# Last unit of a cross-attention kernel: four probability places and a new order on all engines

**Trace summary.** The page is one execution under the profiler, slowest core; times in us unless marked ns, Lnnn a source line. Parts: engine busy times, 40 slices in busy tenths (PEclk is TensorE's granted clock), DMA queues, the critical chain, the costliest instruction groups (busy, mean ns, idle before and its releaser), DMA issues.

```text
span 498.2 us, 10967 instructions
## 1 busy us (share of the span) xinstructions
PE 473.5 (95%) x3460; PEld 444.3 (89%) x3460; DVE 347.9 (70%) x746; ACT 290.6 (58%) x586; POOL 286.8 (58%) x249
## 2 busy tenths in 40 slices
PE   6999989999999999999999999999999999997787
PEld 5485676999999999999999999999999999997687
DVE  0445357877878686969595968778686859696773
ACT  1322377838576575848494838476665748474730
POOL 2282394756658493838474757667483938472521
PEclk9989999999999999999999999999999999999799
DMA  8996275566566656565665656665666666645324
GB/s 243 357 302 176 78 207 149 142 157 182 153 184 165 165 168 164 161 159 173 163 180 140 193 150 181 161 185 152 166 179 160 164 148 171 167 123 146 109 51 142
DMA packets 34826, 83.65 MB, mean 168 GB/s; under 512 B 4874, under 2 KB 20974, under 8 KB 34038
## 3 DMA queue, kind: packets, MB, share of 16 engines
q1 hardware_dynamic: 34806, 83.40, 60.7%
HBM read 30.68 MB, written 9.44 MB: 81 GB/s over the span
## 4 chain that ended last, share of the span: by engine, by line
PE 70%; DMA 10%; DVE 6%; SPq 4%; ACT 4%; issue 3%; POOL 2%; DVEq 0%; ACTq 0%; POOLq 0%
PE q_bank L521 22%; PE o_bank L671 20%; PE v_bank L581 10%; PE q_bank L540 6%; PE s_bank L569 5%; DMA raw_q<-in_wq_rest 3%; DMA q_pack<-rows 2%; PE o_bank L605 2%; DVE o_raw L1196 2%; DMA o_all<-o_raw 2%; DMA rows<-o_raw 1%; SPq L362 1%; PE v_bank L796 1%; PE s_bank L810 1%; PE o_bank L810 1%
## 5 line engine op out<-in xcount | busy, mean ns | idle before, releaser
L891 POOL TENSOR_TENSOR p_lo<-p_raw,p_hi 128x512 fp32r<-128x512 f32 x128 | 164.3, 1294 | 142.8 <-ACT p_hi L1017 140.5
L521 PE MATMUL q_bank<-x_hi,wq_hi 128*117 128x256 f32 (+1 forms) x400 | 114.2, 288 | 0.8 <-DVE wq_lo L1386 0.5
L1026 ACT COPY o_raw<-v_bank 46x512 f32<-46x512 f32 x128 | 72.8, 580 | 64.6 <-PE v_bank L581 62.0
L521 PE MATMUL q_bank<-x_hi,wq_lo 128*117 128x256 f32 (+1 forms) x400 | 109.5, 282 | 0.0
L1196 DVE TENSOR_TENSOR o_raw<-v_bank,o_raw 36x512 f32<-36x512 f32 x128 | 88.6, 693 | 17.5 <-ACT o_raw L1026 14.0
L1183 DVE TENSOR_REDUCE neg_max<-q_bank 128x3 f32<-128x360 f32 (+1 forms) x160 | 88.5, 553 | 12.4 <-PE q_bank L540 8.2
L671 PE MATMUL o_bank<-wo_hi,ot_hi 128*128 128x288 f32 x300 | 90.4, 301 | 0.6 <-DVE ot_hi L1263 0.6
L521 PE MATMUL q_bank<-x_lo,wq_hi 128*117 128x256 f32 (+1 forms) x320 | 90.4, 282 | 0.0
L671 PE MATMUL o_bank<-wo_lo,ot_hi 128*128 128x288 f32 x300 | 86.6, 294 | 0.0
L1016 ACT ACTIVATE p_raw<-s_bank 128x512 f32<-128x512 f32 x128 | 76.5, 598 | 12.2 <-PE s_bank L569 8.0
L581 PE MATMUL v_bank<-p_hi,v_st 128*100 128x256 f32 x256 | 69.2, 292 | 8.0 <-POOL p_lo L891 4.7
(11 more groups left out here) (154 smaller groups left out, 873.5 us busy)
## 6 DMA issues: line engine op xcount, KB each, us to landing
q_pack<-q_hi SPq DMA_DIRECT2D x48, 360.0 KB
x_raw<-in_xt SPq DMA_DIRECT2D x16, 640.0 KB, 6.8
resid<-in_x SPq DMA_DIRECT2D x16, 576.0 KB, 4.7
q_pack<-q_lo SPq DMA_DIRECT2D x48, 180.0 KB
out<-resid SPq DMA_DIRECT2D x15, 576.0 KB, 5.4
o_all<-o_raw SPq DMA_DIRECT2D x64, 128.0 KB, 2.6
o_all<-o_raw SPq DMA_DIRECT2D x48, 64.0 KB
raw_a<-in_wk SPq DMA_DIRECT2D x4, 288.0 KB, 5.2
```

Source lines behind the costliest of these rows:

```text
L521: mm = pe.matmul(bank[0:m, 0:TOK], w[0:k, kk, at:at + m], x[0:k, kk, :], start=(n == 0), stop=(n == len(terms) - 1))
L891: nc.gpsimd.tensor_tensor(p_lo[:, k % RING], p_raw[:, k % RING], p_hi[:, k % RING], ALU.subtract).then_inc(plo_rdy, 1)
L1026: nc.scalar.copy(o_raw[:, 2 * k:2 * k + 2, :], v_bank[k % 2][0:KEPT]).then_inc(kept, 1)
```

**Old kernel.**

- median of 3 runs: 503.53 us
- profiled execution: its own time: 499.96 us
- profiled execution: span: 498.2 us
- TensorE matmul busy: 473.5 us (95%)
- DVE busy: 347.9 us (70%)
- ACT busy: 290.6 us (58%)
- POOL busy: 286.8 us (58%)
- last unit in the profile: scores 0 at 457.5 us, end at 498.2 us

**Reference program.**

```python
# x: (2, 2048, 576), context: (2, 128, 576), 16 heads of 36, float32
enc, vip = context[:, :120], context[:, 120:]
q = heads(x @ Wq.T)
out     = softmax(q @ heads(enc @ Wk.T).T / 6)     @ heads(enc @ Wv.T)
vip_out = softmax(q @ heads(vip @ Wk_vip.T).T / 6) @ heads(vip @ Wv_vip.T)
return out @ Wo.T + vip_out @ Wo_vip.T + x
```

**Patch.** In the last unit alone, pairs 2 and 3 (modulo 4) of the probabilities lie in the buffers of x, which no query projection needs any more: raw and low parts in `x_raw`, high parts in `x_hi`. TensorE makes scores 0 to 3 before values 0. ACT gets an order of its own, in which the old unit's high heads 0 and 1 stand before keeps 2 and 3, and exponentials 6 and 7 together behind them. POOL makes the old unit's low heads 0 and 1, which DVE made. On DVE the reciprocal of the early heads stands before addition 5.

```diff
@@ -147,7 +147,9 @@
         pick = sb("pick", [P, KC + BATCHES, P], F32R)
         ident = sb("ident", [P, P])
 
-        x_raw = sb("x_raw", [P, KC, TOK])
+        at_x = room([P, KC, TOK])
+        x_raw = over("x_raw", at_x, [P, KC, TOK])
+        p_more = over("p_more", at_x, [P, KC, TOK], F32R)
         x_hi = sb("x_hi", [P, KC, TOK], F32R)
         x_lo = sb("x_lo", [P, FULL, TOK], F32R)
         q_hi = sb("q_hi", [WIDE, CHUNKS, TOK], F32R)
@@ -303,6 +305,14 @@
 
         def is_end(j, b):
             return isinstance(j, int) and (j, b) == END
+
+        def ring(j, b):
+            return 2 * RING if is_end(j, b) else RING
+
+        def probs(p, more, j, b, k):
+
+            k %= ring(j, b)
+            return p[:, k] if k < RING else more[:, 1 + 2 * (k - RING):3 + 2 * (k - RING), :]
 
 
         @block.sync
@@ -577,8 +587,8 @@
                 pe.wait_ge(plo_rdy, PAIRS * u + k + 1)
                 for a in range(2):
                     h = 2 * k + a
-                    for p in (p_hi, p_lo):
-                        mm = pe.matmul(v_bank[k % 2][0:VC, a, :], v_st[:, b, h, :], p[:, k % RING, a, :],
+                    for p, more in ((p_hi, x_hi), (p_lo, p_more)):
+                        mm = pe.matmul(v_bank[k % 2][0:VC, a, :], v_st[:, b, h, :], probs(p, more, j, b, k)[:, a, :],
                                        start=(p is p_hi), stop=(p is p_lo))
                 mm.then_inc(pv_ps, 1)
 
@@ -691,22 +701,22 @@
                 if not more:
                     scores(j, b, 0)
                     scores(j, b, 1)
+                    scores(j, b, 2)
+                    scores(j, b, 3)
                     values(j, b, 0)
-                    scores(j, b, 2)
+                    scores(j, b, 4)
                     values(j, b, 1)
-                    scores(j, b, 3)
                     last_spread(0)
                     last_spread(1)
+                    scores(j, b, 5)
                     values(j, b, 2)
                     last_spread(2)
-                    scores(j, b, 4)
+                    scores(j, b, 6)
                     values(j, b, 3)
-                    scores(j, b, 5)
+                    scores(j, b, 7)
                     values(j, b, 4)
-                    scores(j, b, 6)
                     last_output(0, 0)
                     values(j, b, 5)
-                    scores(j, b, 7)
                     last_output(0, 1)
                     values(j, b, 6)
                     last_output(1, 0)
@@ -888,7 +898,8 @@
 
                 u = BATCHES * j + b
                 pool.wait_ge(phi_rdy, PAIRS * u + k + 1)
-                nc.gpsimd.tensor_tensor(p_lo[:, k % RING], p_raw[:, k % RING], p_hi[:, k % RING], ALU.subtract).then_inc(plo_rdy, 1)
+                nc.gpsimd.tensor_tensor(probs(p_lo, p_more, j, b, k), probs(p_raw, x_raw, j, b, k), probs(p_hi, x_hi, j, b, k),
+                                        ALU.subtract).then_inc(plo_rdy, 1)
 
             def low_heads(j, b, i):
 
@@ -967,6 +978,9 @@
                 first_split(4)
                 next_split(0)
                 low_probs(j, b, 5)
+                if not more:
+                    last_low(0)
+                    last_low(1)
                 low_probs(j, b, 6)
                 next_split(1)
                 next_split(2)
@@ -1012,9 +1026,10 @@
 
                 u = BATCHES * j + b
                 act.wait_ge(s_ps, PAIRS * u + k + 1)
-                reach(act, pv_ps, PAIRS * u + k + 1 - RING)
-                nc.scalar.activation(p_raw[:, k % RING], s_bank[k % 2][:], ACT.Exp, scale=SCALE)
-                nc.scalar.activation(p_hi[:, k % RING], s_bank[k % 2][:], ACT.Exp, scale=SCALE).then_inc(phi_rdy, 1)
+                if not RING <= k < ring(j, b):
+                    reach(act, pv_ps, PAIRS * u + k + 1 - ring(j, b) if k >= RING else PAIRS * u + k + 1 - RING)
+                nc.scalar.activation(probs(p_raw, x_raw, j, b, k), s_bank[k % 2][:], ACT.Exp, scale=SCALE)
+                nc.scalar.activation(probs(p_hi, x_hi, j, b, k), s_bank[k % 2][:], ACT.Exp, scale=SCALE).then_inc(phi_rdy, 1)
 
             def keep(j, b, k):
 
@@ -1086,6 +1101,29 @@
                 def first_split(c):
                     if not before:
                         split_wo(c)
+
+                if not more:
+                    old = last_unit(j, b)
+                    for k in range(4):
+                        exponentials(j, b, k)
+                    split_inverse(*old)
+                    exponentials(j, b, 4)
+                    keep(j, b, 0)
+                    exponentials(j, b, 5)
+                    keep(j, b, 1)
+                    high_heads(*old, 0)
+                    high_heads(*old, 1)
+                    keep(j, b, 2)
+                    keep(j, b, 3)
+                    high_heads(*old, 2)
+                    exponentials(j, b, 6)
+                    exponentials(j, b, 7)
+                    keep(j, b, 4)
+                    keep(j, b, 5)
+                    early_inverse()
+                    keep(j, b, 6)
+                    keep(j, b, 7)
+                    return
 
                 next_queries(0)
                 exponentials(j, b, 0)
@@ -1093,12 +1131,10 @@
                 exponentials(j, b, 1)
                 first_split(1)
                 next_queries(1)
-                if before and more:
+                if before:
                     split_inverse(*last_unit(j, b))
                 next_queries(2)
                 exponentials(j, b, 2)
-                if not more:
-                    split_inverse(*last_unit(j, b))
                 first_split(2)
                 keep(j, b, 0)
                 exponentials(j, b, 3)
@@ -1125,8 +1161,6 @@
                     split_max(nj, nb)
                 first_weights(0, 1)
                 keep(j, b, 6)
-                if not more:
-                    early_inverse()
                 first_weights(1, 0)
                 keep(j, b, 7)
                 first_weights(1, 1)
@@ -1305,21 +1339,19 @@
                     normalise(*old, 1)
                     add_low(j, b, 1)
                     normalise(*old, 2)
-                    low_heads(*old, 0)
                     add_low(j, b, 2)
-                    low_heads(*old, 1)
+                    add_low(j, b, 3)
+                    low_heads(*old, 2)
                     low_tails(*old)
-                    low_heads(*old, 2)
-                    add_low(j, b, 3)
                     add_low(j, b, 4)
+                    early_invert()
                     add_low(j, b, 5)
-                    early_invert()
+                    early_low_inverse()
                     output(*old, 0, 0)
                     add_low(j, b, 6)
-                    early_low_inverse()
+                    early_normalise()
                     add_low(j, b, 7)
                     output(*old, 0, 1)
-                    early_normalise()
                     output(*old, 1, 0)
                     return
 
```

**Estimate beforehand.** In the last unit TensorE waits for exponentials, POOL's low parts and DVE's additions, with DVE the limit after the change. Values 7 1.8 us sooner plus about 1 us of gap, less 0.2 us contention, gave 500.9 us, range 499.0 to 503.2.

**Effect.** The kernel now needs 0.64% less time.

The kernel after takes 500.37 us (median), the kernel before 503.32 us in the same comparison. The ratio is 0.9936, 95% interval 0.9918 to 0.9954: faster by about 3.2 us (2.3 to 4.1). The profiled execution of after took 500.11 us.

A forecast was written before the change was run, and what follows sets the result against it.

The forecast's parts named there:

- values 7 (the values products of the last pair) come 1.8 us sooner: Last unit, TensorE: values 7 at about 475.2, 1.8 us sooner, with the last low part at 471.6 instead of 475.61.
- DVE is then the limit: Last unit, DVE: the 1.74 us reciprocal moves ahead of the addition values 7 need, so DVE sets their start.
- About 1 us closes of the gap of 1.16 us: TensorE before the early heads' first products: about 1 us of the 1.16 us wait goes, as the reciprocal starts sooner.
- The two terms of the sum: Last unit: values 7 coming 1.8 us sooner, plus about 1 us saved of the wait before the early heads' products.
- POOL takes two subtractions of 0.68 us off DVE: Last unit: DVE gives two subtractions of 0.68 us to POOL; part of the forecast for values 7, 1.8 us sooner.
- 0.2 us taken off for port contention between POOL and DVE: Last unit, POOL and DVE: port contention was expected to cost 0.2 us of the about 2.8 us gain.
- the tail is fixed: Kernel end: residual store 2.81 us, next residual load 3.81 us in the same tile, and last additions stay unchanged.
- The sum: Whole kernel: about 2.8 us gained, less 0.2 us for port contention, landing near 500.9 us.
- both large terms: Last unit: values 7 1.8 us sooner, and about 1 us of the wait before the early heads' products saved.
- the small one: POOL and DVE in the last unit: the 0.2 us deducted from the gain for port contention.
- The strongest way to the other side: TensorE stays at clock 0.66 through the first output products, additions slip: about 504.8 us; chance of slower overall 0.11.

**Why the prediction was right.**

**Main cause.** The kernel became 0.64% faster (about 3.2 us) by two parts that need each other. First, four places for probabilities let TensorE make scores, and ACT exponentials, ahead of the values; second, DVE's new order makes the steps of the early heads (the last unit's first 8, finished ahead of the rest) and addition 3 ahead of work that can wait. With the places and the lists of TensorE and ACT alone the ratio was 0.9978 (0.9961 to 0.9995), with the early steps alone moved ahead in the kernel before 1.0012 (0.9978 to 1.0046, no effect to be seen), with the places, these lists and DVE's new order, but not POOL's, 0.9931 (0.9891 to 0.9970). In single profiles of the last unit, from its first scores (scores 0) to the old unit's last addition, these took 29.69, 28.99 and 27.57 us, against 29.73 us before and 27.51 us with the full change. That both parts are needed is shown by the timed runs. By what path the second works is open in part: of the 2.12 us between 29.69 and 27.57 us, 1.4 us lie between the values products of pairs 4 and 5, where the first of these profiles was at half clock.

**The forecast that values 7 (the values products of the last pair) come 1.8 us sooner, since the last low part comes sooner.** The size was right, 0.3 us too large; the reason was right in part. Counted from scores 0, the last low part ends 3.4 us sooner (15.9 us, 475.77 - 459.85, against 19.4 us, 476.89 - 457.53), where I had 4.0, and exponentials 4 start 4.9 us sooner, where I had 5. Values 7 start 1.49 us sooner (18.02 against 19.51 us). But before, TensorE started the last output product ahead of values 7 at 476.61 us and values 7 at 477.04 us, so the low part held them up by 0.3 us at most. What had made them late were waits for DVE's additions, 1.42 us ahead of values 4 and 0.95 us ahead of values 5. They are gone, and values 5 start 2.33 us sooner (13.37 against 15.70 us); the earlier low parts are what lets values 6 and 7 keep most of that.

**DVE is then the limit, because its reciprocal moves ahead of the addition that values 7 need.** Right. TensorE waits 0.57 us for that addition. With the reciprocal put back behind it, values 7 started at 17.02 us, 1.0 us sooner, of which about 0.8 us arise where the reciprocal stands, and the total did not change measurably (0.9945 against 0.9936).

**About 1 us closes of the gap of 1.16 us before the first products of the early heads, since the reciprocal starts sooner.** The mechanism held, its size was too large. The gap is 0.65 us, and from values 7 to the early products it is 4.90 us instead of 5.63 us: 0.73 us. The kernel before with the early order alone shows the same fall to 4.87 us. With the reciprocal back behind the addition it was 5.55 us, so the sooner reciprocal is what shortens this part. But that is no gain of its own: what it gives here it takes ahead of values 7, and with it behind, the early products came even sooner, at 22.57 us after scores 0 instead of 22.92 us. The two terms of the sum are not independent.

**POOL takes two subtractions of 0.68 us off DVE.** I counted this as relief, and it is worth nothing that can be measured: with them back on DVE the ratio was 0.9931 against 0.9936. Moved to POOL in the old order, without the scores ahead, they made the kernel slower by 0.47%: POOL reached them late, the first output product waited 1.49 us for them, and in the profile the half clock lasted longer too.

**0.2 us taken off for port contention between POOL and DVE.** No run isolates this term, and the profiles point the other way. Two DVE subtractions that overlapped POOL's took 1.31 and 1.41 us before; the same two took 0.69 and 0.42 us after.

**Behind the old unit's last addition the tail is fixed.** Right: 10.94 us in both profiles, with the store (2.81 us) and the load of the residual into the same tile (3.87 us) in it.

**The sum.** I had 2.6 us and 500.9 us; the profiles show 2.22 us (1.49 + 0.73), the timed runs 3.2 us (2.3 to 4.1) and 500.37 us. That the sum came out so close is partly luck: both large terms were too large, the small one had the wrong sign, and the timed gain is larger than what the profiles show. Why it is larger is left open; there is one profile of each, and the stretches of nearly equal kernels differ by several tenths.

**The strongest way to the other side**, that TensorE stays at half clock and additions slip, happened in part: the granted clock was 0.64, 0.50 and 0.83 in the three windows from 460 to 475, against 0.66, 0.66 and 1.00 before. In the full change it cost little: with 28 extra products in the gaps the clock stayed at 1.00 and the stretch was 0.83 us shorter, without a gain that the timed runs could show (0.9946). With the places and the lists of TensorE and ACT alone it reached the first output products, as I had feared, and the time from values 4 to values 5 was 1.4 us longer than in a profile at full clock.

**What to carry to other kernels.**

More buffers need a producer's order that fills them: in the old list every scores product already stood behind the values that free its place. (This is read from the lists; no run has the places without the order.) When a chain of several engines is pulled forward, look at who stands in front of its next step on each in-order engine; with the places and the lists of TensorE and ACT alone, the step stood behind two additions on DVE, and one of these behind a copy on ACT. Look for the waits that make a stage late ahead of the step that you aim at: the last low part was to come 4 us sooner, but it had held up values 7 by 0.3 us at most. Before a difference between two profiles is put down to an order, compare their clocks: here 1.4 of 2.12 us lay in a part that one of them ran at half clock. And measure a changed stage from its own start: two spans that were equal (498.2 and 498.3 us) hid 2.22 us.

**What the runs showed of the hardware.**

The same DVE subtraction of 32 x 256 (the low part of the old inverse) takes 0.41 us as a rule and took 1.31 us in the last unit before, where it overlapped a subtraction of POOL from 462.73 to 464.00 us and ended at 464.27 us, just behind it. The Trainium skill, page "SBUF — State Buffer", section "SBUF: two separate sides", says that DVE with two SBUF inputs and GpSimd take turns on one port pair, each holding it for its whole instruction; by that rule the trace agrees. After the change POOL ran five subtractions in a row (461.52 to 467.91 us), yet the DVE one was done after 0.69 us (464.85 to 465.54), and the two of POOL's that it fell into took 2.69 us instead of 2.50 us: back-to-back work on POOL did not shut DVE out.

A matmul of 256 columns follows the last one after 0.21 us at the low clock (values 1 of after, 464.36 and 464.57 us) and after 0.11 to 0.12 us at the full one (values 4, 471.80 and 471.91 us). The Trainium skill, page "TensorE: Matmul & The Clock Gate", section "Wait — 56ns, not 53.3ns?", gives N columns over 1.2 GHz and over 2.4 GHz plus 2.5 ns; by that rule the trace agrees. What I had not expected is how unevenly the low level lasts for nearly the same lists: in the windows 465 to 470 and 470 to 475 it was 0.50 and 0.83 after, 0.50 and 0.50 with the old lists of DVE and POOL, 0.81 and 1.00 with the low heads on DVE. A single profile of a stretch with gaps can therefore be off by some tenths of a microsecond, and by 1.4 us where the low level reaches a full stretch of products.

A reciprocal of 256 columns took 1.74 us on DVE with 8 partitions as with 32, four times the subtraction of the same 32 x 256. So long an instruction is worth watching in an in-order list; here, though, moving it changed the total by nothing that could be measured.
